# Key-value products at steps 10 to 30 of a written-out first layer, and a reordered tail

## The edit

The products of batch rows 1 to 4 (p = 0 to 15) each get a step of their own among steps 10 to 30; the steps with a `kv` have none. All splits of q go to VectorE. The loop of steps 8 to 23 is written out. In steps 30 and 31 GpSimd scatters two units a step, so that behind its last split six scatters are left instead of ten; for this the chunk before the last is counted at step 30. In the tail there are three products instead of four, in other banks and in another order; the tables' first parts come ahead of the divisors of the second product; the wait of TensorE for the tables moves behind the first four products at the start of the experts, which also take other banks.

```diff
-TAIL = range(SPLIT - 1, 19)
+TAIL = range(SPLIT, 19)
+BESIDE_STEPS = (10, 11, 12, 14, 15, 16, 18, 19, 20, 22, 23, 24, 26, 27, 28, 30)
...
-        run = lambda eng, first, step, last: pipeline(eng, first, step, last, UNITS, SLOTS)
-        EARLY = {n: 2 * n - 49 for n in range(25, UNITS)}
-        LATE = {n: 2 * n - 48 for n in range(24, UNITS)}
-        tail_banks = lambda p: (v_ps, k_ps, tq_ps)[(p - TAIL[0]) % 3] if p in TAIL else v_ps
+        def run(eng, first, step, last):
+            for n in range(first, last + 1):
+                step(n, n % SLOTS, n // SLOTS)
+        value_of = {n: p for p, n in enumerate(BESIDE_STEPS)}.get
+        tail_banks = lambda p: (v_ps, tq_ps, k_ps)[p - TAIL[0]] if p in TAIL else v_ps
...
         def chunk_counted(n, i, r):
-            if isinstance(n, int) and n >= UNITS:
-                c = CHUNKS - 1
-                return (c, c % TWO, c % (SLOTS // CU)) if n == UNITS else None
+            c = CHUNKS - 2 if n == UNITS - 2 else CHUNKS - 1 if n == UNITS else None
+            if n >= UNITS - 2:
+                return None if c is None else (c, c % TWO, c % (SLOTS // CU))
...
# TensorE, tail
             run(pe, -1, step, UNITS - 1)
+            whole_values(nc, pe, z, TAIL[0], tail_banks(TAIL[0]), SPLIT)
             count(UNITS, 0, 0)
             sums(UNITS - 1, SLOTS - 1, UNITS // SLOTS - 1)
-            values(TAIL[0])
+            pe.wait_ge(z.q_full, UNITS)
+            pe.wait_ge(g["t_split"], UNITS)
+            whole_values(nc, pe, z, TAIL[1], tail_banks(TAIL[1]), SPLIT)
             pe.wait_ge(g["k_read"], UNITS)
             pe.wait_ge(g["base_moved"], CHUNKS)
-            whole_values(nc, pe, z, TAIL[1], tail_banks(TAIL[1]), TAIL[0])
-            pe.wait_ge(z.q_full, UNITS)
-            pe.wait_ge(g["t_split"], UNITS)
-            whole_values(nc, pe, z, TAIL[2], tail_banks(TAIL[2]), TAIL[0])
+            whole_values(nc, pe, z, TAIL[2], tail_banks(TAIL[2]), SPLIT)
             kv(UNITS + 1, 1, UNITS // SLOTS)
-            whole_values(nc, pe, z, TAIL[3], tail_banks(TAIL[3]), TAIL[1])
...
# ScalarE, tail
-            round_next(TAIL[0])
-            rows(LATE[UNITS - 1])
+            rows(TAIL[0])
             round_sums(UNITS + 1, 1, UNITS // SLOTS)
-            for p in TAIL[:3]:
-                rows(p)
             round_kv(UNITS + 1, 1, UNITS // SLOTS)
-            rows(TAIL[3])
+            rows(TAIL[1])
+            rows(TAIL[2])
...
# VectorE, splits of q
             def split_next(p):
-                if p is not None and not by_pool(p):
+                if p is not None:
...
# VectorE, tail
             split_keys(UNITS - 1, SLOTS - 1)
-            split_next(TAIL[0])
-            divisors(LATE[UNITS - 1])
+            divisors(TAIL[0])
             route_and_place(UNITS, 0, UNITS // SLOTS)
             table_experts()
             split_sums(UNITS + 1, 1, UNITS // SLOTS)
-            divisors(TAIL[0])
             table_owners()
+            table_offsets()
             divisors(TAIL[1])
-            table_offsets()
+            table_rows()
             divisors(TAIL[2])
-            table_rows()
             table_names()
-            divisors(TAIL[3])
...
# GpSimd
-                placed(n - SCATTER_LAG, at(i, -SCATTER_LAG), r if i >= SCATTER_LAG else r - 1)
-                split_xn(n, i)
-                scatter(n - SCATTER_LAG, at(i, -SCATTER_LAG))
+                if n >= UNITS - 2:
+                    placed_rows(2 * n - UNITS - SCATTER_LAG + 2)
+                    split_xn(n, i)
+                    placed_rows(2 * n - UNITS - SCATTER_LAG + 3)
+                else:
+                    placed(n - SCATTER_LAG, at(i, -SCATTER_LAG), (n - SCATTER_LAG) // SLOTS)
+                    split_xn(n, i)
+                    scatter(n - SCATTER_LAG, at(i, -SCATTER_LAG))
...
-            run(pool, -2, step, UNITS - 1 + SCATTER_LAG)
+            run(pool, -2, step, UNITS - 1)
+            for n in range(UNITS - CU, UNITS):
+                placed_rows(n)
             load_sorted(pool, 1)
...
# experts, TensorE (value_banks: before gu, ht, y, ht, y; after y, ht, gu, ht, y)
-            pe.wait_ge(z.first_sems["tables_made"], 2)
-            load_owners(0)
-            values(START[0], TAIL[1])
-            values(START[1], TAIL[2])
-            values(START[2], TAIL[3])
+            for p, before in zip(START[:3], TAIL, strict=True):
+                values(p, before)
             for i in range(2):
                 turn(i, i, False)
             values(START[3], START[1])
+            pe.wait_ge(z.first_sems["tables_made"], 2)
+            load_owners(0)
             four_pairs(0, True, False)
```

More of the change, by code:

```diff
@@ L64, in program @@
         z.loaded = [[whole.enter_context(nc.semaphore(f"loaded{u}_{i}")) for i in range(4)] for u in range(2)]
-        (z.q_full, z.q_rounded, z.q_split, z.q_split_pool, z.kv_split, z.v_ready, z.zsum_ready, z.zinv_ready, z.rows_ready, z.index_ready,
+        (z.q_full, z.kv_split, z.v_ready, z.zsum_ready, z.zinv_ready, z.rows_ready, z.index_ready,
          z.turned_ready, z.turned_copied, z.set_up) = (
             whole.enter_context(nc.semaphore(f"value_{name}")) for name in
-            "q_full q_rounded q_split q_split_pool kv_split v_ready zsum_ready zinv_ready rows_ready index_ready turned_ready turned_copied set_up".split())
+            "q_full kv_split v_ready zsum_ready zinv_ready rows_ready index_ready turned_ready turned_copied set_up".split())
         z.kvf = sb("kvf", [P, len(WHOLE_ROWS), z.KD, z.NV])
@@ L168, in mm3 @@
     return nc.tensor.matmul(out, lhs[1], rhs[0], start=False, stop=last, **kw)
-def by_pool(p):
-    return p % 2 == 0
 def parked(z, v):
@@ L286, in first_layer @@
                  "row_based row_masked row_found row_ready row_kept base_moved sums_done m_rounded m_split kv_ready "
-                 "kv_rounded q_rounded q_split q_split_pool tables_made")
+                 "kv_rounded q_rounded q_split tables_made")
         w_loaded = [z.whole.enter_context(nc.semaphore(f"w_loaded{i}")) for i in range(3)]
@@ L315, in row_closed @@
             return None
-        run = lambda eng, first, step, last: pipeline(eng, first, step, last, UNITS, SLOTS)
-        EARLY = {n: 2 * n - 49 for n in range(25, UNITS)}
-        LATE = {n: 2 * n - 48 for n in range(24, UNITS)}
-        BESIDE = 5
-        tail_banks = lambda p: (v_ps, k_ps, tq_ps)[(p - TAIL[0]) % 3] if p in TAIL else v_ps
-        of_step = lambda table, n: table.get(n) if isinstance(n, int) else None
+        def run(eng, first, step, last):
+            for n in range(first, last + 1):
+                step(n, n % SLOTS, n // SLOTS)
+        assert len(BESIDE_STEPS) == SPLIT
+        value_of = {n: p for p, n in enumerate(BESIDE_STEPS)}.get
+        tail_banks = lambda p: (v_ps, tq_ps, k_ps)[p - TAIL[0]] if p in TAIL else v_ps
+        values_before = lambda n: sum(s < n for s in BESIDE_STEPS)
         gate_ps = v_ps[:, 0, 0:KD * E].rearrange("p (k e) -> p k e", e=E)
[L328 to L332, removed]
+        kv_bank = lambda b: m_ps if b == UNITS // ROW - 1 else v_ps
         def whole(b):
@@ L428, in keys @@
                             count(n, i, r)
-                            if not beside(n, i, r):
-                                kv(n, i, r)
-                            values(of_step(EARLY, n))
                     m.then_inc(g["k_ready"], 1)
@@ L454, in sums @@
                     if first and there(n, 1):
[L456 to L460, removed]
+                        pe.wait_ge(g["m_split"], r * TWO + i // ROW)
                     for t in range(UT):
@@ L479, in kv @@
                     pe.wait_ge(g["m_split"], b + 1)
+                    if there(n) and values_before(n):
+                        pe.wait_ge(z.rows_ready, UT * values_before(n))
                     for j in range(KD):
@@ L484, in kv, with values @@
                     m.then_inc(g["kv_ready"], 1)
-            def values(p):
+            def values(n):
+                p = value_of(n)
                 if p is not None:
-                    banks = tail_banks(p)
-                    pe.wait_ge(z.kv_split, ORDER[p] // ROW + 1)
-                    pe.wait_ge(g["q_split_pool"] if by_pool(p) else g["q_split"], p // 2 + 1)
+                    banks = v_ps
+                    pe.wait_ge(z.kv_split, (n - 1) // ROW)
+                    pe.wait_ge(g["q_split"], p + 1)
                     if p:
@@ L509, in step @@
                 keys(n, i, r)
-                if beside(n, i, r):
-                    kv(n, i, r)
+                kv(n, i, r)
                 sums(n - 1, at(i, -1), r if i else r - 1)
-                values(of_step(LATE, n))
+                values(n)
             pe.wait_ge(g["consts"], 6)
@@ L623, in step @@
                     round_weights((0, 1, 2))
-                rows(of_step(LATE, n - 1))
                 round_turned(n + 1, at(i, 1))
@@ L627, in step @@
                     norm_apply(n + 2, at(i, 2))
```

(48 more changed lines are left out.)

## The program it belongs to

```python
xn = layernorm(x)
# linear attention
q, k, v = split(xn @ W, 3)
q = elu(q) + 1; k = elu(k) + 1
KV = einsum('bld,blh->bhd', k, v)
Z = 1 / (einsum('bld,bd->bl', q, k.sum(axis=1)) + EPS)
s = einsum('bld,bhd,bl->blh', q, KV, Z)
# experts, one per row
expert_idx = argmax(xn @ gate_w.T)
g = silu(wd[e] @ (relu(wg[e] @ xn)**2 * (wu[e] @ xn)))   # e = expert_idx of the row
x = x + s * g
# second layer: blockwise softmax attention and a gate
```

## Baseline

| what | before |
|---|---|
| time, median of 3 (lowest to highest) | 550.27 us (549.64 to 550.29) |
| the profiled execution's own time | 555.51 us |
| its span in the profile | 553.9 us |
| granted TensorE clock, mean | 0.987 of full |
| TensorE (PE) busy | 508.8 us, 92% |
| VectorE (DVE) busy | 453.5 us, 82% |
| ScalarE (ACT) busy | 391.8 us, 71% |
| GpSimd (POOL) busy | 323.4 us, 58% |

### One profiled run, no edit

One profiled execution on the slowest core, in us unless ns is written; L12 is line 12 of the kernel. 1 busy time (PEld: TensorE's weight loads), 2 busy tenths in 40 slices (PEclk: granted clock), 3 DMA queues, 4 the chain that ended last, 5 costly groups with the idle time before them and its releaser, 6 DMA issues.

```text
span 553.9 us, 12747 instructions
## 1 busy us (share of the span) xinstructions
PE 508.8 (92%) x3554; PEld 468.5 (85%) x3555; DVE 453.5 (82%) x1467; ACT 391.8 (71%) x891; POOL 323.4 (58%) x403
## 2 busy tenths in 40 slices
PE   1899999999999898698899998889999999999995
PEld 0899999999999897498899987668888888888884
DVE  4698888899977665558878774799999999999985
ACT  3687777778777853366677764567888888888884
POOL 4458887878767646222122105876888888787400
PEclk9999999999999999899999999899999999999998
DMA  8833233232311004546677746134655665565311
GB/s 230 219 94 115 83 109 107 85 103 86 105 49 40 30 31 142 125 113 192 196 242 224 228 138 207 57 110 91 139 140 115 128 138 134 114 135 131 78 59 57
DMA packets 59548, 68.07 MB, mean 123 GB/s; under 512 B 11880, under 2 KB 53744, under 8 KB 59504
## 3 DMA queue, kind: packets, MB, share of 16 engines
q1 hardware_dynamic: 45104, 39.73, 23.9%
q0 software_dynamic: 14400, 27.80, 20.8%
HBM read 40.25 MB, written 27.26 MB: 122 GB/s over the span
## 4 chain that ended last, share of the span: by engine, by line
PE 36%; DVE 32%; issue 14%; POOL 7%; ACT 6%; DMA 2%; DVEq 1%; another core or an unknown queue 1%; POOLq 0%; SPq 0%; ACTq 0%
PE gu_ps L1109 5%; PE v_ps L1510 4%; PE q_ps L1488 4%; PE t_ps L1085 3%; PE y_ps L1128 3%; DVE res L696 2%; DVE stats L661 2%; POOL four L1857 2%; POOL rstd L1875 2%; PE s_ps L1530 2%; DVE kf L702 2%; DVE k L708 2%; DVE xt L689 2%; DVE zg L1737 2%; DVE att L1778 1%
## 5 line engine op out<-in xcount | busy, mean ns | idle before, releaser
L1857 POOL DMA_INDIRECT four<-expert_rows,gather_u x64 | 68.7, 1073 | 41.4 <-DMA expert_rows<-y 23.0
L950 POOL DMA_INDIRECT sorted_rows<-xn,row_u x64 | 65.0, 1016 | 15.4 <-issue 14.2
L1488 PE MATMUL q_ps<-xt,wqk 128*128 128x256 f32 x256 | 63.0, 390 | 0.8 <-ACT xt L1606 0.8
L934 POOL TENSOR_TENSOR xn<-xn 128x512 fp32r<-128x512 f32 x32 | 42.9, 1341 | 33.0 <-ACT xn L551 32.9
L1510 PE MATMUL v_ps<-wvo,xt 128*128 128x256 f32 x256 | 60.6, 379 | 0.0
L209 POOL DMA_DIRECT2D four<-sorted_rows x36 | 19.4, 540 | 67.9 <-issue 39.9
L1488 PEld LDWEIGHTS q_ps<-xt,wqk 128*128 128x128 f32 x256 | 50.3, 197 | 8.2 <-ACT xt L1606 1.0
L1875 POOL TENSOR_TENSOR rstd<-var_eps,neg_half 128x4 f32<-128x4 f32 x32 | 38.5, 1202 | 21.0 <-DVE var_eps L1731 10.3
L1510 PEld LDWEIGHTS v_ps<-wvo,xt 128*128 128x128 f32 x256 | 46.3, 190 | 5.0
L1626 ACT ACTIVATE xn2nd<-res,shift,rstd 128x256 f32<-128x256 f32 (+1 forms) x64 | 34.8, 594 | 8.6 <-POOL shift L1877 8.3
L579 ACT ACTIVATE k<-kf 128x512 fp32r<-128x512 f32 x32 | 20.2, 632 | 29.0 <-DVE kf L702 26.9
(11 more groups left out here) (254 smaller groups left out, 1783.2 us busy)
## 6 DMA issues: line engine op xcount, KB each, us to landing
expert_rows<-y SPq DMA_DIRECT2D x36, 256.0 KB, 2.9
four<-in_L_attn_x SPq DMA_DIRECT2D x32, 256.0 KB
out_rows<-att SPq DMA_DIRECT2D x32, 256.0 KB, 2.3
res<-in_L_attn_x POOLq DMA_DIRECT2D x24, 256.0 KB
four<-sorted_rows SPq DMA_DIRECT2D x36, 128.0 KB, 2.4
four<-sorted_rows POOLq DMA_DIRECT2D x36, 128.0 KB, 2.8
wdn<-in_L_ffn_wd SPq DMA_DIRECT2D x2, 512.0 KB, 7.0
sorted_rows<-res SPq DMA_DIRECT2D x8, 128.0 KB, 5.6
```

Of the source, the lines that this page charges most:

```text
L934: nc.gpsimd.tensor_tensor(xn2[:, s, 1], xn[:, i], xn2[:, s, 0].bitcast(F32), ALU.subtract).then_inc(g["xn_split"], 1)
L950: nc.gpsimd.indirect_dma_start(out=z.sorted_dram.ap(), out_offset=bass.IndirectOffsetOnAxis(ap=row_u[:, i // CU, k:k + 1], axis=0), in_=xn ...
L1488: m = nc.tensor.matmul(q_ps[:, j, :], wqk[:, k, j * P:(j + 1) * P], xt[:, i % 2, k, :], start=(j == 0 and k == 0), stop=(k == KD - 1), ski ...
L1857: nc.gpsimd.indirect_dma_start(out=moe[:, i % SLOTS, t, :], out_offset=None, in_=z.expert_dram.ap(), in_offset=bass.IndirectOffsetOnAxis(a ...
```

## Measured

Faster: a run takes 2.3% less time than it did.

| what | before | after |
|---|---|---|
| time, median (lowest to highest) | 550.28 us (549.64 to 550.69) | 537.74 us (536.87 to 538.75) |
| ratio, 95% interval | | 0.9773 (0.9750 to 0.9796) |
| the profiled execution's own time | 555.51 us | 538.56 us |
| its span | 553.9 us | 536.9 us |

The kernel is 12.5 us faster. The profiled execution of before ran 5.2 us over its median, that of after 0.8 us, so the two traces differ by 17.0 us. In both, the span is 1.6 to 1.7 us shorter than the execution's own time; that of before is longer than the median only because that execution was slow. Most of what the trace of before has too much probably lies in its tail, where ScalarE waits 4.66 us for a release by a queue that the profile does not know; no other trace of this study has that wait.

What follows compares the result with a forecast made beforehand. The prediction took TensorE to bound the first layer, unevenly; 550.3 us less 5 us for spreading the products and 7 us for the tail gave 538 us, range 530 to 546 us.

Steps and rivals of the forecast that it cites:

- 5 us from spreading the products: First layer, steps 10 to 30: products in steps of their own give back 5 of 8.1 us that TensorE loses.
- 7 us from the tail: Tail: products no longer wait for the tables, last scatters leave sooner; the experts' transposes start about 7 us sooner.
- 1 us counted with the spreading: Between 104 and 125 us: TensorE starts 175 products, about 1.0 us short; counted in the 8.1 us lost.
- the strongest rival: Sixteen longer steps: VectorE becomes the limit, 0.7 us each, and written-out steps stall fetching code: 554 us; chance of slower 0.06.
- its first one: First layer: TensorE bounds it unevenly, 184 starts without idle time at 62 to 83 us, 175 at 104 to 125 us.
- 5 of 8.1 us: First layer: of 8.1 us lost by TensorE, 7.1 of them between 167 and 216 us, 5 us come back.
- VectorE would keep some of it back: Steps with products: VectorE's waits will not all vanish, so 5 of the 8.1 us are expected back.
- that the last scatters leave sooner: Tail: last scatters leave sooner, named beside products and tables running side by side; no size of its own within 7 us.
- the 4.66 us: Tail: ScalarE waited 4.66 us before rounding the last sums; nothing the diff removes, so left in the forecast.

## Review

### Why the time came out as forecast, and the sum did not

The forecast was 538 us, 5 us from spreading the products and 7 us from the tail; the measured time was 537.74 us. The total held by luck: of its terms the tail was 4.4 us too large, and one of 5.7 us, the loop, was missing but for 1 us counted with the spreading, and the two errors nearly cancelled. Measured one on top of the other the parts are 5.7 (loop written out), 4.2 (products spread) and 2.6 us (tail), 12.5 in all. The shares belong to this order; the products spread with the loop kept was not run.

**Main cause: the loop of steps 8 to 23, on VectorE.** Writing out the loop, to which the sum gave no term of its own and which the strongest rival named only as a danger (stalls on fetching code), gave the largest single part: with the loop written out alone, with all else as before, the kernel took 544.54 us, 5.7 of the 12.5 us. It was one engine's loop: with VectorE's program alone written out the kernel took 544.91 us, with VectorE's alone looped 550.97 us against 549.84 us before.

The step of the prediction that failed here is its first one, that TensorE has no idle time between 62 and 83 us (184 starts in 21 us) and is about 1.0 us short between 104 and 125 us; its sum charged the loop with nothing more. The two rows are read rightly, but they stood for all sixteen steps, and writing the loop out got no price. Between 83 and 104 us there were 179 starts and between 125 and 145 us 168, where the kernel with the loop written out has 186 and 177. The first of these stretches, before and then with the loop written out (busy us of PE, PEld, DVE, ACT and POOL with starts in brackets, then clock, DMA share, GB/s):

```profile
83.00:104.00 21.00, 20.84 (x179) 20.17 (x178) 18.23 (x69) 16.09 (x30) 17.19 (x21) 1.00 0.28 101
```

```profile
83.00:104.00 21.00, 21.00 (x186) 20.90 (x185) 19.03 (x71) 16.77 (x32) 17.84 (x22) 1.00 0.32 105
```

Over the 91 us from 54 to 145 us there were 768 starts before and 798 with VectorE written out: 30, or 3.4 us, were lost, of which the busy time of 89.73 us shows only 1.27. From step 7 to step 24 the looped kernel took 93.3 us and the written-out one 88.8; these 4.5 us lie within the interval of the 5.7 us, which is 3.7 to 6.9. The page of before gave a second sign: the chain that ended last ran 32% on VectorE, and inside the loop it lay mostly on VectorE's rows and "issue", which is no picture of a stage bound by TensorE; written out, the same stretch of the chain lies on TensorE's rows.

The Trainium skill, "Perfetto Trace Analysis", section "Identifying the Most-Contended Engine", warns that the busy share of matmuls is no good measure of how near TensorE is to its peak, and names, beside the work done against the peak, the busy share of weight loads. The trace agrees: 87.34 us of weight loads in those 91 us before and 90.54 us with VectorE written out.

How the looped program of VectorE costs time was narrowed down, not isolated. The loss is not spread over all looped steps. Counted from one pass of VectorE over q to the next, the kernel before lost 0.62 us against the written-out one where the loop is entered (step 7 to 8), 0.56 us over the jump back (step 15 to 16), and 0.46, 0.46, 1.15 and 1.12 us in steps 9, 13, 17 and 21, the four that close a batch row; the others differ by at most 0.17 us, one way or the other. In steps 17 and 21 VectorE got to its split of the keys after GpSimd had started a split of its own, and needed 1.39 and 1.51 us for it instead of 0.68. With VectorE alone looped that happened in all four of these steps (1.31 to 1.47 us), and each was 1.10 to 1.17 us longer than written out. What made VectorE late is less sure: in step 17 it idled 0.18 and 0.17 us on "issue" ahead of two instructions before that split. From step 16 to step 24, the second pass, which has no jump back inside, the looped kernel took 43.91 us and the written-out one 41.64 us, so the jump back cannot be all of it. A loop that ran only once would have told more, but its profile shows 12525 instructions against 12510 written out, so the registers were gone with the jump (543.90 us, as written out).

**Spreading the products: the mechanism right, the size near.** Forecast were 5 of 8.1 us, one of which the loop owned. Measured beside the written-out loop, spreading (with all splits of q moved to VectorE and the order inside the steps changed for it) gave 4.2 us: 540.32 us with the tail of before, against 544.54 us. The reason was as told: squeezed into the last steps, TensorE started 323 products in 43 us even with the loop written out; spread, 330 in 38 us, without a wait for the bank. That VectorE would keep some of it back did not show: TensorE was without idle time from 62 to 205 us.

**The tail: wrong edit, and too large a size.** Forecast were 7 us, above all because the experts' first products would no longer wait for the tables. The tail as a whole was worth 2.6 us (540.32 us with the tail of before, 537.74 us after, intervals that just overlap). With the wait for the tables put back and all else as after the kernel took 537.95 us, so in the new tail that wait was worth nothing that can be told from zero: without it the products start earlier and TensorE then idles until the sorted rows are loaded. What held was named in half a sentence, that the last scatters leave sooner: with ten scatters instead of six, all else as after, the kernel took 541.66 us, 3.9 us more. In the tail of before the same six scatters were worth only 1.3 us (540.32 us with ten, 538.98 with six), so the 3.9 us belong to the scatters and the new order together; what order and banks give by themselves is not settled. The size of 7 us was read off one execution. In its trace the transposes started 29.0 us after VectorE began its pass over the last step's q (209.97 to 238.98 us); with the very same tail behind a written-out loop it was 23.2 us (204.35 to 227.57 us). Most of that difference is the 4.66 us for which ScalarE sat before the last sums; the prediction left them in as nothing the change removes, and no other trace has them. With the products spread and the tail of before it was 20.9 us (202.81 to 223.67 us), with two products fewer in the stretch, and after it was 17.4 us (203.19 to 220.57 us): 3.5 us are the tail's own in the traces.

**The strongest rival** was that VectorE becomes the limit in the sixteen longer steps and that written-out code stalls, to 554 us. Half of its premise is there: VectorE's splits of q take a median of 1233 ns after, against 682 ns for the eight it had before.

The line of that split in the trace after (minimum, median and maximum in ns, first and last start):

```profile
L756 DVE TENSOR_TENSOR qs<-res,qs x16: 681/1233/2350, 70.5 to 195.7; 128x512 fp32r<-128x512 f32 x16
```

But a step with a product is longer by 1.4 us of TensorE, and VectorE was busy 19.30 of 21 us between 104 and 125 us without TensorE waiting. No stall on code showed; written out, VectorE ran faster. The Trainium skill, "Runtime: NRT & Kernel Launch", section "Instruction fetch mechanics", says that instruction fetch runs ahead in order and that a taken branch to code that is not held forces a fetch, one reason why written-out code is preferred. The 0.56 us lost over the jump back may be such a fetch, but the 2.27 us lost in the second pass have no jump back inside; no run here separates the fetch from the registers.

### What to carry to other kernels

Count TensorE's starts per us in each stretch and compare them with the fullest written-out stretch; a busy share near 100% can hide some per cent (20.84 of 21 us busy with 179 starts against 186). Where the chain of waits runs on another engine inside a loop, write out that engine's program alone as a first probe: here it alone was worth 4.9 us. A step in which VectorE runs a little late can lose more than the delay, when its two-input instruction then meets GpSimd's. Before pricing the removal of a wait, look for what ends next: the wait for the tables cost nothing where the load of the scattered rows ended later.

### What the runs showed of the hardware

- A two-input VectorE instruction on 128 x 512 elements (both in SBUF) takes 0.68 us alone and up to 2.35 us beside GpSimd's work. In step 17 of the looped kernel it ended 0.55 us after GpSimd's split did (113.83 + 1.29 to 114.28 + 1.39 us), as if it had waited for it. The trace of after repeats this: its 13 splits of q that took over 1 us all ended 0.54 to 0.56 us after a split of GpSimd. The Trainium skill, "SBUF — State Buffer", section "Who interferes with whom", says that a VectorE instruction with two inputs in SBUF contends with a GpSimd instruction that reads SBUF, and that the order of issue decides which of the two is held up. The 1.39 us agree, as GpSimd had started first; the 2.35 us do so less plainly, as there VectorE started at 195.71 us, ahead of GpSimd's split at 196.20 us, though beside a scatter that GpSimd had started at 195.23 us.
- Four more scatters at the end, mostly 1.26 us apart, cost 3.9 us of the whole kernel, though the last one started only 2.4 us later in the trace: it also took 5.84 us to land instead of 3.71, beside three loads of 128 KB each that were issued within 0.9 us of it. After, the same loads were issued 1.5 to 2.4 us behind the last scatter. That the loads slowed it is argued from their times, not shown by a run.
- After 1.86 us of waiting for the load, the granted clock of TensorE averaged 0.63 of full over 4.5 us, by this window of after, and a product that takes 1.9 us elsewhere took 3.16 us; from 222.0 to 224.5 us it was 0.50, the lower of the two levels, 1.2 instead of 2.4 GHz:

```profile
220.00:224.50 4.50, 3.93 (x14) 3.29 (x15) 0.36 (x1) 1.38 (x3) 1.87 (x4) 0.63 0.70 221
```

  With the wait for the tables put back, 2.90 us of idle time earlier were followed by a product at full pace (1.98 us), and the product behind the transposes, started 0.4 us later than after (222.47 against 222.07 us), took 1.91 us instead of 3.16. What decides between the two gaps stays open; that the wait cost nothing may owe something to it.
